# Outer attention with two heads' values side by side and packed denominators; the first norm fed from eight tiles

**Trace summary.** How to read it: one execution, slowest core, us unless ns; L and a number is a source line. 1 busy time by engine, 2 the same in 40 slices (tenths; PEclk the granted TensorE clock), 3 DMA queues, 4 the chain that set the end, 5 groups by cost and what they waited for, 6 DMA issues and landing times.

```text
span 2522.1 us, 31860 instructions; the slowest of 8 cores (2505.8 to 2522.1 us)
## 1 busy us (share of the span) xinstructions
PE 2140.5 (85%) x9743; PEld 863.6 (34%) x9936; DVE 980.7 (39%) x1431; ACT 1180.5 (47%) x1461; POOL 779.2 (31%) x991
## 2 busy tenths in 40 slices
PE   3679999999987777778799999997777699999995
PEld 1232222222222432223244444442223244444443
DVE  3444444444432745655322222214666522222213
ACT  1119999999997225775232111103767323111100
POOL 2122222222212535565411521224656511321100
PEclk9889999999999999898899999999999899999996
DMA  6112000000022520002443455440002254445447
GB/s 150 50 29 48 9 9 9 9 1 1 1 67 28 167 69 9 9 14 30 67 68 54 80 83 77 93 67 9 9 5 39 37 76 63 77 75 78 79 65 241
DMA packets 58335, 135.73 MB, mean 54 GB/s; under 512 B 6464, under 2 KB 9024, under 8 KB 58176
## 3 DMA queue, kind: packets, MB, share of 16 engines
q0 software_dynamic: 44352, 84.95, 22.6%
q1 hardware_dynamic: 13824, 48.75, 6.2%
HBM read 201.83 MB, written 16.78 MB: 87 GB/s over the span
## 4 chain that ended last, share of the span: by engine, by line
PE 64%; ACT 10%; issue 8%; DMA 8%; DVE 6%; POOL 3%; SPq 0%; DVEq 0%; ACTq 0%; POOLq 0%; another core or an unknown queue 0%
PE SC L1465 22%; PE CX L1537 6%; PE CX L649 6%; PE FL L1537 6%; PE SC L635 5%; ACT E L688 4%; PE FL L535 4%; PE FL L967 3%; PE SC L471 3%; DMA x1s<-xt 3%; PE CX L1140 2%; PE SC L931 2%; DMA out<-xr 2%; ACT Ei L1115 1%; DMA xt<-x 1%
## 5 line engine op out<-in xcount | busy, mean ns | idle before, releaser
L1465 PE MATMUL SC<-hn,w 128*128 128x512 bf16 x2694 | 609.6, 385 | 53.8 <-ACT hn L1378 17.6
L688 ACT ACTIVATE E<-SC,negB 128x1024 bf16<-128x1024 f32 x512 | 538.6, 1119 | 22.5 <-PE SC L635 19.6
L1465 PEld LDWEIGHTS SC<-hn,w 128*128 128x128 bf16 x2752 | 271.2, 99 | 391.7 <-issue 78.7
L1479 ACT ACTIVATE gg<-SC,params 128x512 bf16<-128x512 f32 x168 | 115.2, 687 | 446.8 <-PE SC L1465 446.8
L1501 DVE SCALAR_TENSOR_TENSOR h<-SC,params,gg 128x512 bf16<-128x512 f32 (+1 forms) x176 | 131.8, 750 | 490.9 <-ACT gg L1479 481.6
L649 PE MATMUL CX<-E,va 128*128 128x512 bf16 x995 | 297.1, 380 | 5.0 <-issue 3.0
L635 PE MATMUL SC<-qT,kT 64*128 64x512 bf16 x1024 | 200.5, 385 | 40.0 <-ACT E L688 30.9
L571 POOL TENSOR_TENSOR sq<-qraw 128x512 bf16<-128x512 bf16 x64 | 66.5, 1038 | 391.0 <-DVE qraw L546 391.0
L1115 ACT ACTIVATE Ei<-SC,negBi 128x1024 bf16<-128x1024 f32 x144 | 154.1, 1083 | 63.8 <-PE SC L1104 63.3
L535 PE MATMUL FL<-hT,wqk 128*128 128x512 bf16 x488 | 171.1, 387 | 1.4 <-issue 0.7
L1435 POOL DMA_DIRECT2D w<-w1g_t x84 | 44.7, 532 | 375.5 <-PE SC L1465 365.3
(11 more groups left out here) (141 smaller groups left out, 2571.8 us busy)
## 6 DMA issues: line engine op xcount, KB each, us to landing
w<-w_t POOLq DMA_DIRECT2D x64, 352.0 KB, 5.6
w<-w1a_t POOLq DMA_DIRECT2D x84, 256.0 KB, 4.8
w<-w1g_t POOLq DMA_DIRECT2D x84, 256.0 KB, 3.9
xt<-x SPq DMA_DIRECT2D x32, 512.0 KB, 4.5
x1s<-xt SPq DMA_DIRECT2D x16, 512.0 KB, 5.7
xr<-x1s SPq DMA_DIRECT2D x16, 512.0 KB, 5.8
out<-xr SPq DMA_DIRECT2D x16, 512.0 KB, 6.6
wqi<-wqkv_qk POOLq DMA_DIRECT2D x16, 256.0 KB, 4.4
```

The lines of the kernel that those rows point to most:

```text
L688: e.activation(E[n % 4], SC[n % 2], AF.Exp, bias=negB[:, g % 2:g % 2 + 1], scale=0.125).then_inc(*ex.up(g, n))
L1465: m = e.matmul(ps, w1[slot][:, c * 128:(c + 1) * 128], hn[:, c, hf * 512:(hf + 1) * 512], start=c == 0, stop=c == 7)
L1479: e.activation(gg[hf], SC[1][:, hf * 512:(hf + 1) * 512], AF.Gelu, bias=b1g_sb[:, l, u:u + 1]).then_inc(*f_gl.up(l, ms, u, hf))
```

**Old kernel.**

| what | value |
|---|---|
| profiled execution, its own time | 2524.61 us |
| span of its slowest core | 2522.1 us |
| TensorE matmul busy | 2140.5 us (85%) |
| ScalarE busy | 1180.5 us (47%) |
| VectorE busy | 980.7 us (39%) |
| mean granted TensorE clock | 0.950 |
| exponentials of the outer attention | 512, 538.6 us busy |

**Computes.**

```python
# x: (8, 2048, 1024) float32, one batch element per core; d = 64, 16 heads
h = layernorm(x)                                  # the first norm
q, k, v = (heads(h @ W + b) for W, b in ((Wq, bq), (Wk, bk), (Wv, bv)))
q, k = rope3d(q), rope3d(k)
attn = softmax(einsum('bhqd,bhkd->bhqk', q, k) / 8)   # all 2048 x 2048, per head
x = x + einsum('bhqk,bhkd->bhqd', attn, v) (heads joined) @ Wo + bo
y = layernorm(x); r = y
for l in range(2):                                # the inner network
    y = y + local_attention(shift(y), window 512) @ wo[l]
    y = y + gated_gelu_ffn(layernorm(shift(y)) * g[l] + b[l])
out = x + y
```

**Patch.** In the first norm, input tiles rotate through eight float32 views of the context buffer, V is evicted six tiles behind rather than five, Wv comes in halves by output column, the norm and maximum of Q and K stand one step later, and the next projections' weights are loaded earlier. In the outer attention, V is stored without ones; the contexts of the two heads go to column halves of one PSUM bank, and the denominators to four groups of 32 columns of the other bank, for two heads and two chunks, every second step. Six buffers of exponentials rotate instead of four. VectorE adds the two chunks' denominators into 32-row pieces and takes the reciprocal in four parts. The inner layers' weight loads are waited for with one semaphore instead of several.

```diff
...
-        va = SB("va", [128, NT, 8, 3, 64], BF16, outer)
+        va = SB("va", [128, NT, 8, 2, 64], BF16, outer)
+        E45 = [SB(f"E{i}", [128, 1024], BF16, outer) for i in (4, 5)]; SB("pad4", [128, 6144], BF16, outer)
...
+        XS = [ctxT.bitcast(F32)[:, i, :] for i in range(8)]
...
         def sp_x_tile(e, t):
-            if t >= 3:
-                e.wait_ge(*h_rdy.at(t - 3))
-            e.dma_start(xt[t % 3], x_d[t * 128:(t + 1) * 128, :]).then_inc(*x_ld[t % 3].up(t, by=16))
+            if t >= 8:
+                e.wait_ge(*h_rdy.at(t - 8))
+            e.dma_start(XS[t % 8], x_d[t * 128:(t + 1) * 128, :]).then_inc(*x_ld[t % 8].up(t, by=16))
...
-            for t in range(NT + 5):
+            for t in range(NT + 7):
                 if t < NT:
-                    e.wait_ge(*x_ld[t % 3].at(t))
-                    dve_row_stats(e, 0, t, xt[t % 3])
+                    e.wait_ge(*x_ld[t % 8].at(t))
+                    dve_row_stats(e, 0, t, XS[t % 8])
                 if 1 <= t <= NT:
                     dve_ln1_apply(e, t - 1)
-                if t >= 5:
-                    if t == 5:
+
+                s, r = divmod(t - 7, 4)
+                if t >= 10 and r == 3:
+                    for j in (2 * s, 2 * s + 1):
+                        dve_qk_max(e, 0, j)
+                if 6 <= t < NT + 6:
+                    if t == 6:
                         e.wait_ge(*bvr.at("bv"))
-                    dve_v_evict(e, t - 5)
-
-                s, r = divmod(t - 6, 4)
-                if t >= 6:
+                    dve_v_evict(e, t - 6)
+                if 7 <= t and s < 4:
                     for j in (2 * s, 2 * s + 1):
                         if r == 0:
                             dve_qk_raw(e, 0, j)
                         elif r == 1:
                             dve_qk_sin(e, 0, j)
-                        elif r == 2:
-                            dve_qk_max(e, 0, j)
             dve_bound(e, 0)
...
                 e.wait_ge(*v_mm.at(t, h))
                 pairs = lambda a: a[:, h * 512:(h + 1) * 512].rearrange("p (a d) -> p a d", a=8)
-                e.tensor_tensor(va[:, t, :, 2 * h, :], pairs(SC[t % 2]), pairs(b_rep), ALU.add).then_inc(*v_ev.up(t, h))
+                e.tensor_tensor(va[:, t, :, h, :], pairs(SC[t % 2]), pairs(b_rep), ALU.add).then_inc(*v_ev.up(t, h))
...
         def pool_ln1(e):
-            for c in range(DC):
-                e.dma_start(wvo[:, c, :], dw["wv_r"][c]).then_inc(*wv_ld[c].up("wv", by=16))
+            for h in range(2):
+                for c in range(0, DC, 2):
+                    e.dma_start(wvo[:, c:c + 2, h * 512:(h + 1) * 512],
+                                dw["wv_r"][c:c + 2, :, h * 512:(h + 1) * 512].rearrange("c p n -> p c n")
+                                ).then_inc(*wv_ld[4 * h + c // 2].up("wv", by=16))
             pool_wqk(e, 0)
-            e.memset(va[:, :, :, 1, :], 1.0).then_inc(*vones.up("ones"))
+            e.memset(ones, 1.0).then_inc(*vones.up("ones"))
             for s in range(4):
                 for j in (2 * s, 2 * s + 1):
                     pool_qk_square(e, 0, j)
-                if s == 3:
+                if s == 1:
                     for g in (1, 2, 3):
                         pool_wqk(e, g)
                 for j in (2 * s, 2 * s + 1):
@@ -466,15 +476,20 @@
                 if t >= 2:
                     e.wait_ge(*v_ev.at(t - 2, h))
                 for c in range(DC):
-                    if t == 0 and h == 0:
-                        e.wait_ge(*wv_ld[c].at("wv"))
+                    if t == 0 and c % 2 == 0:
+                        e.wait_ge(*wv_ld[4 * h + c // 2].at("wv"))
                     i = e.matmul(SC[t % 2][:, h * 512:(h + 1) * 512], HT(c, t * 128, 128),
                                  wvo[:, c, h * 512:(h + 1) * 512], start=c == 0, stop=c == 7)
                 i.then_inc(*v_mm.up(t, h))
 
         def pe_ln1(e):
             e.wait_ge(*idl.at("idb"))
-            for t in range(NT + 4):
+            for t in range(NT + 6):
+
+                s, r = divmod(t - 5, 4)
+                if t >= 9 and r == 0:
+                    for j in (2 * s - 2, 2 * s - 1):
+                        pe_qk_norm(e, 0, j)
                 if t < NT:
                     e.wait_ge(*h_rdy.at(t))
                     if t >= 2:
@@ -483,19 +498,15 @@
                         i = e.transpose(TP1[t % 2][:, c * 128:(c + 1) * 128],
                                         h1[t % 2][:, c * 128:(c + 1) * 128], idb)
                     i.then_inc(*h_tp.up(t))
-                if t >= 4:
+                if 4 <= t < NT + 4:
                     e.wait_ge(*hT_ev.at(t - 4))
                     pe_v(e, t - 4)
-
-                s, r = divmod(t - 5, 4)
-                if t >= 5:
+                if t >= 5 and s < 4:
                     for j in (2 * s, 2 * s + 1):
                         if r == 0:
                             pe_qk_proj(e, 0, j, 0, 8)
-                        elif r == 1:
+                        elif r == 2:
                             pe_qk_rot(e, 0, j)
-                        elif r == 2:
-                            pe_qk_norm(e, 0, j)
             pe_bound(e, 0)
...
         def pe_ctx(e, g, n):
+
+
             s, kc = divmod(n, 16)
             e.wait_ge(*ex.at(g, n))
+            if kc == 0 and (g or s):
+                e.wait_ge(*cx_ev.at(*((g, s - 1) if s else (g - 1, 3)), "ctx"))
             for h in range(2):
-                if kc == 0 and (g or s):
-                    e.wait_ge(*cx_ev.at(*((g, s - 1) if s else (g - 1, 3)), h))
-                m = e.matmul(CX[:, h * 512:(h + 1) * 512], v_ones(va, kc, g, h),
-                             E[n % 4][:, h * 512:(h + 1) * 512], start=kc == 0, stop=kc == 15)
+                m = e.matmul(CX[64 * h:64 * h + 64, 0:512], va[:, kc, g, h, :],
+                             E[(64 * g + n) % 6][:, h * 512:(h + 1) * 512], start=kc == 0, stop=kc == 15)
+            if kc == 15:
+                m.then_inc(*cx_mm.up(g, s, "ctx"))
+            if kc % 2 == 0:
+                return
+            if kc == 1 and (g or s):
+                e.wait_ge(*cx_ev.at(*((g, s - 1) if s else (g - 1, 3)), "den"))
+            for h in range(2):
+                for k in range(2):
+                    r = 64 * h + 32 * k
+                    m = e.matmul(CX[r:r + 32, 512:1024], ones, E[(64 * g + n - 1 + k) % 6][:, h * 512:(h + 1) * 512],
+                                 start=kc == 1, stop=kc == 15)
             if kc == 15:
                 m.then_inc(*cx_mm.up(g, s))
 
@@ -685,51 +707,41 @@
             if n == 0:
                 e.wait_ge(*bd_n.at(g))
             e.wait_ge(*sc_mm.at(g, n))
-            e.activation(E[n % 4], SC[n % 2], AF.Exp, bias=negB[:, g % 2:g % 2 + 1],
+            e.activation(E[(64 * g + n) % 6], SC[n % 2], AF.Exp, bias=negB[:, g % 2:g % 2 + 1],
                          scale=0.125).then_inc(*ex.up(g, n))
-
-        def act_recip(e, g, s, part):
-            before = (g, s - 1) if s else (g - 1, 3) if g else None
-            if part == 0:
-                e.wait_ge(*cx_ev.at(g, s, 0))
-                if before:
-                    e.wait_ge(*dn_r.at(*before))
-                e.activation(lden[0:64, :], CA[64:128, :], AF.Ln).then_inc(*dn_l.up(g, s, 0))
-            elif part == 1:
-                e.wait_ge(*cx_ev.at(g, s, 1))
-                e.activation(lden[64:128, :], CB[0:64, :], AF.Ln).then_inc(*dn_l.up(g, s, 1))
-            else:
-                e.wait_ge(*dn_l.at(g, s, 1))
-                if before:
-                    e.wait_ge(*cx_out.at(*before, 1))
-                e.activation(rden, lden, AF.Exp, scale=-1.0).then_inc(*dn_r.up(g, s))
 
         def act_outer(e):
             for g in range(DC):
                 for n in range(64):
                     act_exp(e, g, n)
-                    if n % 16 in (4, 6, 8) and (g or n >= 16):
-                        act_recip(e, *((g, n // 16 - 1) if n >= 16 else (g - 1, 3)), n % 16 // 2 - 2)
                 if g + 1 < DC:
                     act_bound(e, g + 1)
-            for part in range(3):
-                act_recip(e, 7, 3, part)
 
         def dve_ctx_evict(e, g, s):
+            e.wait_ge(*cx_mm.at(g, s, "ctx"))
+            if g or s:
+                e.wait_ge(*cx_out.at(*(g, s - 1) if s else (g - 1, 3)))
+            e.tensor_copy(CA, CX[:, 0:512]).then_inc(*cx_ev.up(g, s, "ctx"))
+
             e.wait_ge(*cx_mm.at(g, s))
-            if g or s:
-                e.wait_ge(*cx_out.at(*(g, s - 1, 1) if s else (g - 1, 3, 1)))
-                e.wait_ge(*dn_r.at(*(g, s - 1) if s else (g - 1, 3)))
-            e.tensor_copy(CA, CX[:, 0:512]).then_inc(*cx_ev.up(g, s, 0))
-            e.tensor_copy(CB, CX[:, 512:1024]).then_inc(*cx_ev.up(g, s, 1))
+            for h in range(2):
+                e.tensor_copy(CB[64 * h:64 * h + 32, :], CX[64 * h:64 * h + 32, 512:1024]).then_inc(*dn_l.up(g, s, h))
+            for h in range(2):
+                e.wait_ge(*dn_l.at(g, s, h))
```

(64 more changed lines are left out.)

**Outcome.** Run time went up by 2.1%.

The kernel takes 2579.35 us after the change (median of four runs, 2574.74 to 2583.59) against 2525.11 us before (2521.06 to 2529.36). The ratio is 1.0214, 95% interval 1.0186 to 1.0242: slower by 54 us.

What follows compares the result with a forecast made beforehand. ScalarE was taken to pace the outer loop, with neither engine full in the first norm. The sum was 2527 - 35 (first norm) - 10 (loop) + 2 (longer end) = 2484 us, range 2440 to 2535 us.

Steps and rivals of the forecast that it cites:

- relief of ScalarE: Outer loop: three reciprocal operations of 0.63 us per 16 steps leave pacing ScalarE, 1.9 us a slice, 60 us in 32 slices.
- TensorE stalls 1 to 2 us a slice, 30 to 60 us in all: Outer loop: VectorE's eviction grows to seven operations, 4.8 us; next denominators are asked for after some 3.6 us, so TensorE stalls.
- the loop still 10 us shorter: Outer loop: TensorE's stalls and reciprocals ahead of rotary work eat most of ScalarE's 60 us, leaving -10 us.
- again 0.58 us: Outer loop, TensorE: context pair 0.39 us plus denominators 0.39 us every second step, if column tiles overlap; 0.58 us as before.
- the strongest rival: Outer loop: column tiles don't overlap or reciprocals exceed 1 us each; 3 us a slice lost, 96 us, kernel 2588 us; slower 0.13.
- about -35 us: First norm: later V evict, input tiles fetched ahead and half of Wv take back half of VectorE's 70.9 us idle.
- The longer end, +2 us: End of the outer attention: the last slice's longer end costs 2 us.
- The merged weight waits, priced at nothing: Inner layers' weight loads: the merged weight waits nothing, so no term in the sum.

**Why the prediction was wrong.**

**The forecast.** I forecast 2484 us (2440 to 2535), faster; it is 2579.35 us, slower. The outer loop, from the first to the last score matmul, was to become 10 us shorter and became 95.2 us longer (616.6 to 711.8 us). Of its two parts, the relief of ScalarE was forecast at 60 us, with column tiles at no cost, and the two together brought about 12 to 14 us, and VectorE's block was forecast at 30 to 60 us and cost 107.6 us.

**The main cause.** The kernel is slower because VectorE empties the context and denominator banks with seven operations in one block, some 5 us, at the end of each of the 32 slices of 16 steps, and TensorE needs VectorE within that time. With the same arithmetic and the block spread over six steps, between the operations that rotate and norm the next Q and K, with denominators asked for four steps later and ten buffers of exponentials, the kernel took 2469.7 us instead of 2579.4 us, and the loop 604.2 us instead of 711.8 us. That is 107.6 us of loop, more than the whole 95.2 us by which the loop had grown. With the denominators held back and ten buffers, but the block left as it was, the kernel took 2546.7 us, so that 77 us hang on the order of VectorE's operations alone.

**The step that failed: "TensorE stalls 1 to 2 us a slice, 30 to 60 us in all", and the loop still 10 us shorter.** The stall itself was close, just above the upper end: 63.5 us over 31 waits, 2.0 us each. What I left out are two consequences. After 25 of these 31 stalls the granted clock falls: at one of them it was 0.99 over the block, 0.52 in the stretch behind it and 1.00 afterwards, and the mean from 300 to 700 us is 0.93 where it had been 1.00. If only the two levels occur, 0.93 means 14% of the time at 1.2 GHz, and by this estimate some 50 us of a loop of 711.8 us are lost. At the lower level a step with a projection took 1.64 us (from the exponential at 417.25 us to the next at 418.89 us) instead of 0.98 us. The mean distances between exponentials agree: steps 5 and 6 of a slice take 3.7 us together against 2.1 us in the kernel with the block spread, about 1.5 us a slice, which makes 49 us if it holds for all 32. The second consequence is that the block also delays the rotation and norm of the next Q and K, for which TensorE waits as well. Holding back the denominators alone removed their wait, but from 230 to 780 us 49.4 us of waits for these operations took the place of 50.2 us, and the kernel still took 2546.7 us.

**The relief of ScalarE, "60 us in 32 slices".** The three reciprocal operations a slice did leave ScalarE, but TensorE, 94% busy in the loop before, was nearly full behind it. With the new first norm, ScalarE's reciprocals taken out and nothing put on column tiles, the loop fell only from 618.5 to 580.8 us, 38 us, with TensorE busy 97%. I had set the two engines beside each other and did not ask what TensorE's step alone would allow.

**Column tiles, "again 0.58 us".** They do run side by side, as I supposed. But I compared busy times (and the row of the context gives 264.1/442 = 0.60 us a pair, not 0.58), in which the overlap of groups is hidden; what counts is the distance between starts. Here are TensorE's steps before, and then after (start us, us, line):

```profile
407.83 0.39 PE L635 MATMUL SC<-qT,kT 64*128 64x512 bf16 x2
408.16 0.39 PE L535 MATMUL FL<-hT,wqk 128*128 128x512 bf16 x1
408.38 0.59 PE L649 MATMUL CX<-E,va 128*128 128x512 bf16 x2
408.91 0.39 PE L635 MATMUL SC<-qT,kT 64*128 64x512 bf16 x2
```

```profile
426.14 0.39 PE L644 MATMUL SC<-qT,kT 64*128 64x512 bf16 x2
426.46 0.39 PE L544 MATMUL FL<-hT,wqk 128*128 128x512 bf16 x1
426.78 0.41 PE L660 MATMUL CX<-E,va 128*64 128x512 bf16 x2
427.12 0.40 PE L671 MATMUL CX<-E,ones 128*32 128x512 bf16 x4
427.45 0.39 PE L644 MATMUL SC<-qT,kT 64*128 64x512 bf16 x2
427.77 0.39 PE L544 MATMUL FL<-hT,wqk 128*128 128x512 bf16 x1
428.09 0.41 PE L660 MATMUL CX<-E,va 128*64 128x512 bf16 x2
428.43 0.39 PE L644 MATMUL SC<-qT,kT 64*128 64x512 bf16 x2
```

Before, a step is 1.08 us. After, it is 1.31 us with denominators and 0.98 us without, 1.145 us in the mean. A full-width projection gives way to a full-width context after 0.22 us, but to a column-tiled one after 0.32 us, and each tiled group takes 0.33 us until the next. So 0.53 us of context became 0.34 + 0.33/2 = 0.50 us, and the projection before it lost 0.10 us. By these distances TensorE's work grew by 0.065 us a step, 29 us in the 448 steps that have a projection; the other 64 are paced by ScalarE. The loops bear out most of it: 604.2 us with column tiles and the block spread, 580.8 us with full width and no reciprocals, 23 us apart, with TensorE 97% busy in either.

The Trainium skill, page "TensorE: Matmul & The Clock Gate", section "Part 3: Packing small matmuls — row/col tiling", gives a measured speedup of 2.38 for three column tiles of 32 at 512 columns. The trace agrees as to overlap: four such matmuls hold the array 0.33 us, where four full-width ones one after the other would take an estimated 4 x 0.22 = 0.88 us, 2.7 times as long.

**The reciprocals, which the strongest rival feared at "over 1 us each".** They take 0.94 us for 128 columns, and they are all but harmless: leaving them out saved 8 us of the kernel, and 3 us once the denominators were held back, neither clear of the noise. The rival's price for the loop, 96 us, and its 2588 us for the kernel match the measured 95.2 us and 2579.35 us only by accident; of its two causes, the column tiles do overlap and the reciprocals did not make the loss.

**The first norm, "about -35 us".** Right, and undersized: the first score comes 47.5 us earlier, and with this part and the merged weight waits alone the kernel took 2479.2 us against 2523.5 us. VectorE's wait for V fell from 70.9 to 20.5 us. I had taken back only half of it.

**The longer end, +2 us.** From the last score to the start of the last multiplication it is 6.6 us before (802.7 to 809.3) and 11.0 us after (850.4 to 861.4), 4.4 us more. Of that nothing is seen at the end of the kernel: what follows the last score grew by 2.6 us, and by 3.2 us with the old outer attention and the new first norm. The merged weight waits, priced at nothing, were never measured by themselves.

**What to carry to other kernels.**

When an operation moves to an engine with idle time, ask how long a block it forms in that engine's order, and which work of the critical engine stands behind it; 64% busy was enough to stop the loop, and 74% was harmless once spread and asked for later. Removing the one wait that the profile names can move the stop to the next operation behind the same block, so look at the block, not the wait. Compare matmul arrangements by the distance between starts in a full stretch, neighbours included, not by busy time or passes.

**What the runs showed of the hardware.**

- A change of tile shape cost TensorE about 0.10 us: a full-width 512-column matmul before another full-width one gave way after 0.22 us, before a column-tiled one after 0.32 us, at granted clock 1.00.
- Of 31 stops of TensorE, nearly all of 2.0 to 2.4 us, 25 were followed by a stretch at the lower clock (0.52 in one window), and six were not. With the denominators held back, a stop of 2.6 us was followed by 1.6 us at 1.00 and then by a stretch at 0.51. In the kernel with VectorE's block spread, 25 waits of at most 0.8 us left the clock at 1.00 from 300 to 700 us.
- VectorE's reciprocal took 942 ns for 128 float32 columns, 7.4 ns a column; a copy from PSUM took 691 ns for 512, 1.35 ns a column, so that a column of the reciprocal takes about 5.5 times as long. The Trainium skill, page "VectorE: DVE Perf Modes", section "Walkthrough: the 8-slice pipeline in each mode", says that the reciprocal is an iterative divide with a repeat count of 8; no run here shows that count.
- An operation on 32 partitions was hardly cheaper than one on 128: a copy of 32x512 out of PSUM took 680 ns, one of 128x512 691 ns, and a sum of 32x512 690 ns. This is why two copies and four sums on 32 rows each made the block so long.
